# Two early batch units for fields 8 to 11 in place of two late ones for fields 12 to 15, in a pairwise kernel product

### What is the reference?

```python
B, F, E = (512, 32, 64)
e = jnp.stack([tbl_0[ids[:, 0]], ..., tbl_31[ids[:, 31]]], axis=1)   # (512, 32, 64)
row_idx, col_idx = np.triu_indices(32, k=1)                          # 496 pairs
p = e[:, row_idx, :]
q = e[:, col_idx, :]
z = jnp.einsum('bpe,fpe,bpf->bp', p, kernel, q)                      # (512, 496)
h = jnp.concatenate([z, dense_ctx], axis=1)                          # (512, 512)
h = jnp.maximum(h @ W_top1 + b_top1, 0.0)
h = jnp.maximum(h @ W_top2 + b_top2, 0.0)                            # (512, 256)
y = h @ W_top3                                                       # (512, 1)
```

### What was edited?

Quad (4, 5) makes batch units with stages 0 and 1 too, one at the head of the blocks of stage 5 and one at that of stage 6; the four "pairs" blocks of stages 0 and 1 with stages 4 and 5 go; quad (6, 7) makes batch units from stage 12 on, in place of stage 10, and its blocks with stages 10 and 11 become "fold" blocks. So 28 pairs, 32 batch and 52 fold blocks become 24, 32 and 56, and 33 matmul rounds of summing become 32. A batch unit set back this way needs the later of its stages, which the new `stage_of` tells the plan.

```diff
@@ -46,7 +46,9 @@
 QUADS = [(J, J + 1) for J in range(0, NJ, 2)]
 ROW_QUADS = [(4, 5), (6, 7)]
-BATCH_FROM = {(4, 5): 6, (6, 7): 10}
+BATCH_FROM = {(4, 5): 6, (6, 7): 12}
+
+UNITS_BACK = {5: [((4, 5), 0)], 6: [((4, 5), 1)]}
 FOLD_FROM = 9
 WHOLE = [((6, 7), 9)]
@@ -92,6 +94,11 @@
+def stage_of(block):
+
+    return max(block.J, quad_of(block.m)[1]) if block.kind == "batch" else block.J
+
+
 def blocks():
@@ -99,12 +106,15 @@
     out, late, early = [], [], 0
     for J in range(NJ):
         units, groups, single = [], [], []
+        for q, m in UNITS_BACK.get(J, []):
+            units.append([Block("batch", q[0], m, half) for half in range(2)])
+        back = [m for some in UNITS_BACK.values() for q, m in some if J in q]
         for q in QUADS:
             if q[1] < J:
                 whole = J < FOLD_FROM or (q, J) in WHOLE
                 kind = "batch" if BATCH_FROM.get(q, NJ) <= J else "pairs" if whole else "fold"
                 if kind == "pairs":
-                    single += [[Block(kind, m, J)] for m in q]
+                    single += [[Block(kind, m, J)] for m in q if m not in back]
                 else:
                     (units if kind == "batch" else groups).append([Block(kind, q[0], J, half) for half in range(2)])
             elif q[0] < J:
@@ -370,13 +380,13 @@
-        while block[n].J not in turned:
+        while stage_of(block[n]) not in turned:
             while todo[0] not in landed:
                 lookup()
             while len(pending) > 1 and max(pe, can_begin(pending[0])) + SUM_US <= landed[todo[0]]:
                 add_sum()
             turn()
-            if block[n].J in turned:
+            if stage_of(block[n]) in turned:
                 add_sums(max(0, len(pending) - 1), 1)
@@ -384,7 +394,7 @@
-        pe = max(pe, turned[block[n].J], product.get(n - NU, 0)) + BLOCK_US
+        pe = max(pe, turned[stage_of(block[n])], product.get(n - NU, 0)) + BLOCK_US
```

### What did one profiled run look like?

One profiled execution on the slowest core, in us unless ns is written; L12 is line 12 of the kernel. 1 busy time (PEld: TensorE's weight loads), 2 busy tenths in 40 slices (PEclk: granted clock), 3 DMA queues, 4 the chain that ended last, 5 costly groups with the idle time before them and its releaser, 6 DMA issues.

```text
span 213.1 us, 4278 instructions
## 1 busy us (share of the span) xinstructions
PE 206.9 (97%) x1264; PEld 88.5 (42%) x1264; DVE 160.4 (75%) x164; ACT 145.7 (68%) x1057; POOL 118.8 (56%) x126
## 2 busy tenths in 40 slices
PE   7999998999999999999999999999999999999994
PEld 2355543333453535454453444444344333333441
DVE  0697548688888998989999987999899999801000
ACT  0555412101599796999999989999899999921313
POOL 4777877777777777887777787773113231100000
PEclk9999999999999999999999999999999999999999
DMA  5555956145128458399999999999996989600000
GB/s 159 175 168 170 299 119 178 28 94 159 32 42 264 124 134 261 73 193 282 243 272 295 248 285 229 217 233 215 225 200 136 185 173 201 126 0 0 0 0 0
DMA packets 14655, 34.28 MB, mean 161 GB/s; under 512 B 4141, under 2 KB 4401, under 8 KB 14505
## 3 DMA queue, kind: packets, MB, share of 16 engines
q0 software_dynamic: 6816, 16.79, 39.6%
q1 hardware_dynamic: 6152, 15.05, 22.8%
q10 hardware_dynamic: 1664, 2.18, 3.3%
HBM read 16.18 MB, written 0.00 MB: 76 GB/s over the span
## 4 chain that ended last, share of the span: by engine, by line
PE 68%; issue 11%; DVE 9%; DMA 5%; POOL 3%; ACT 2%; ACTq 1%; DVEq 0%
PE u_ps L888 21%; PE z_ps L920 11%; PE u_ps L596 7%; PE u_ps L872 6%; DVE prod L810 5%; DMA gathered<-in_tbl,ids_sb 5%; PE u_ps L843 5%; DVE early L810 3%; PE t_ps L852 3%; PE u_ps L883 3%; PE u_ps L933 2%; PE t_ps L819 2%; PE z_ps L843 2%; PE u_ps L835 2%; PE u_ps L878 2%
## 5 line engine op out<-in xcount | busy, mean ns | idle before, releaser
L739 ACT ACTIVATE early<-early 128x64 f32<-128x64 f32 x512 | 122.4, 246 | 3.8 <-DVE early L810 3.8
L739 ACT ACTIVATION_READ_ACCUMULATOR early<-early 128x1 f32 x512 | 98.2, 192 | 0.0
L889 PE MATMUL u_ps<-factor,k_sb 64*128 64x512 f32 x160 | 79.1, 612 | 0.0
L888 PE MATMUL u_ps<-factor,k_sb 64*128 64x512 f32 x160 | 78.7, 610 | 0.4 <-DVE early L810 0.4
L679 POOL DMA_INDIRECT gathered<-in_tbl,ids_sb x64 | 62.1, 970 | 19.5 <-issue 19.5
L810 DVE TENSOR_TENSOR prod<-u_ps,split 128x1024 f32<-128x1024 f32 x52 | 60.5, 1217 | 3.6 <-PE u_ps L889 2.9
L810 DVE TENSOR_TENSOR prod<-u_ps,factor 128x1024 f32<-128x1024 f32 x40 | 46.4, 1218 | 6.0 <-PE u_ps L889 6.0
L888 PEld LDWEIGHTS u_ps<-factor,k_sb 64*128 64x128 f32 x160 | 26.8, 186 | 44.6 <-issue 42.4
L687 POOL DMA_DIRECT2D prod<-prod x26 | 24.1, 927 | 31.9 <-DVE prod L810 31.4
L679 POOL DMA_INDIRECT quads<-in_tbl,ids_sb x32 | 32.7, 1023 | 12.1 <-issue 9.4
L810 DVE TENSOR_TENSOR early<-u_ps,quads 128x1024 f32<-128x1024 f32 x32 | 37.6, 1217 | 2.2 <-PE u_ps L872 2.2
(11 more groups left out here) (52 smaller groups left out, 133.8 us busy)
## 6 DMA issues: line engine op xcount, KB each, us to landing
prod<-prod POOLq DMA_DIRECT2D x26, 512.0 KB, 5.9
k_sb<-in_kern SPq DMA_DIRECT2D x9, 768.0 KB, 5.7
split<-factor SPq DMA_DIRECT2D x48, 64.0 KB
prod<-in_tbl ACTq DMA_DIRECT2D x8, 224.0 KB
early<-in_hot_ids SPq DMA_DIRECT2D x4, 256.0 KB, 4.4
swapped<-factor SPq DMA_DIRECT2D x8, 128.0 KB, 5.2
gathered<-in_tbl,ids_sb POOLq DMA_INDIRECT x64
w_sb<-in_w SPq DMA_DIRECT2D x1, 1024.0 KB
```

The source lines that it names most:

```text
L739: last = act.activation(one, one, ACT.Copy, accum_out=batch_z[:, 2 * (w % 2) + t, z:z + 1])
L888: pe.matmul(u[:, 0, :], k[0:E, :], factor[0:E, J, :], start=True, stop=True)
L889: last = pe.matmul(u[:, 1, :], k[E:P, :], factor[E:P, J, :], start=True, stop=True)
```

### How fast was the old version?

| | before |
|---|---|
| median of 3 | 215.19 us |
| the profiled execution, its time | 214.88 us |
| its span | 213.1 us |
| TensorE matmul busy | 206.9 us (97%) |
| VectorE busy | 160.4 us (75%) |
| ScalarE busy | 145.7 us (68%) |
| GpSimd busy | 118.8 us (56%) |
| granted TensorE clock | 1.0 |

### Faster or slower?

Slower: a run takes 1.8% more time than it did.

| | before | after |
|---|---|---|
| median, 5 runs each | 215.38 us | 218.99 us (218.71 to 220.9) |
| ratio to before, 95% interval | | 1.0185 (1.0151 to 1.0218) |
| span of the profiled execution | 213.1 us | 219.1 us |
| its mean granted TensorE clock | 1.0 | 0.983 |
| fold transfers of 512 KB | 26 | 28 |

The change costs 3.6 us; whether it is over 2% stays open, as the interval reaches 1.0218. Medians are over all runs of a kernel, ratios leave disturbed ones out, so the two can differ a little. The profiled execution of the changed kernel took 220.9 us, the slowest of its five, at a mean clock of 0.983; three others had 0.992, and one had 1.0 and took 218.71 us. So the sizes read from its trace are at the upper end of what the change costs.

The account below looks back on a forecast made before the run. From 30 to 186 us one TensorE-VectorE chain with 124 unchanged products of 1.15 us bounds the kernel, so only VectorE's idle time can change: 215.2 - 2.0 + 0.3 = 213.5 us, range 211.7 to 215.7 us.

Parts of the forecast that it names:

- TensorE holds VectorE up between 40 and 62 us: VectorE idled 1.82, 0.87, 1.62 and 0.87 us there waiting for TensorE; two sums fewer would win about 2 us.
- The added sum at 90 to 120 us: One sum more (1.00 us) from stages 10 and 11, mostly hidden under a busy VectorE; charged 0.3 us.
- The strongest way to a slower kernel: Two added transfers delay lookups of stages 12 to 14 some 4 us, mostly showing at a turn: about 217.0 us.

### Why was the prediction wrong?

The prediction was 213.5 us, in a range of 211.7 to 215.7 us, with 0.04 for slower by over 2%. The change made the kernel slower, 218.99 us against 215.38 us, ratio 1.0185 (1.0151 to 1.0218).

**The main cause.** The change turns four batch blocks into fold blocks, which adds two fold transfers of 512 KB at 95 to 115 us. There the DMA engines were full already (1.06 and 1.04 of their time at 100 to 120 us), with lookups, matrices, fold transfers and the 1.5 MB of the tower's weights, and the fold transfers issued from 107 us on took 12 to 13 us to land. With two more of them the transfer that the sum ahead of block 71 needs took 14.72 us, where it had taken 11.5 to 12.3 us and had come just in time. That block can't be given its slot of products before this sum has run, TensorE takes its instructions in order, and so it stood for 3.31 us; its clock fell within this wait and was at the lower level for 6.8 us in that execution. Three runs show it. With two fold transfers of the stretch, as many as the change adds, cut to an eighth, and every order kept, the kernel took 216.73 us: 2.3 of the 3.6 us came back in the median, 1.0 to 3.8 us in the single executions. With the added transfers kept and the weights loaded at about 50 us instead, it took 214.67 us (ratio 0.9968), and the awaited transfer landed in 11.8 us. With the weights moved to 138 us the stall moved there with them (a transfer of 12.95 us, a wait of 3.66 us) and the kernel took 220.57 us. Neither load alone makes the full stall; the sum of them in one stretch does. A smaller part is that one sum more falls among the blocks just ahead of this one: four products come 1.4 us later there, with the weights in the stretch or out of it, and 0.6 us later with the two transfers of that sum cut to an eighth.

**Step by step.**

- *TensorE holds VectorE up between 40 and 62 us, and two sums fewer there win 2.0 us.* The mechanism was right, the size too large. By product 20 (product n is VectorE's multiplication for block n), 1.49 us were won (0.74 us late at product 0, 0.75 us early at product 20). Of this 0.85 us was given back at product 32, where the plan now runs two sums in a row (72.04 us, 1.85 us). At product 64 the balance was 1.24 us.
- *The added sum at 90 to 120 us costs 0.3 us, since it hides under VectorE.* This is the step that failed. The matmuls of the sum were priced, and what a sum waits for was not. Where the plan put a sum among the blocks of that stretch, four products came 1.4 us later (a wait of 0.70 us for its transfer and a sum of 1.07 us), and at the sum ahead of block 71 the wait and the clock behind it took 5.8 us, in the profiled execution. A "fold" sum doesn't only take 1.00 us of TensorE; it takes two transfers through the DMA engines, and its slots are free only when they have landed. The sum was made in a stretch where the profile before showed two such transfers taking 12.7 and 13.0 us.
- *The strongest way to a slower kernel: the added megabyte delays the landings by some 4 us, to 217.0 us.* The direction was right: the sum ahead of block 71 ran at 123.54 us against 119.30 us before, 4.2 us later, and both loads together were what stood in the way. That the size is that of the forecast delay is partly luck: 1.8 us of it is that the awaited transfer was issued later (108.77 against 107.00 us), and 2.4 to 3.2 us that it took longer to land. What was wrong is who waits, and the weight that was given to it. It was said that lookups would hold up a turn; no wait for a lookup is in the profile after. The fold transfers themselves hold up a sum. In the kernel before, the sum ahead of block 71 had its transfer just in time (its weight load waited 0.76 us for it), so there was less than 0.8 us of slack behind which 4 us could hide. With so little slack such a delay was a likely case; the prediction left its 217.0 us outside its range, which ended at 215.7 us, and added nothing for it to the sum.
- *Nothing was said of the clock.* With matmuls on zeros put into the wait, the granted clock stayed at 1.0 and the kernel took 218.37 us in place of 218.99 us, in the two traces 2.0 us less. After the empty stretch of 3.3 us the sum took 1.94 us at a granted clock of 0.50, and 1.07 us with the filling. The loss is there without it too: one execution of the changed kernel had it at 1.0 all through and took 218.71 us. The Trainium skill, TensorE: Matmul & The Clock Gate, section "What's actually happening", says that the lower clock is the state of an idle TensorE and that activity releases it. By that rule the trace agrees: the clock fell while TensorE stood, and the filled wait kept it up.

Two explanations fell. One was that only the order had shifted. With the awaited blocks computed two blocks earlier, their transfer was issued at 105.91 us in place of 108.77 us and landed at 123.2 us, nearly as before (17.3 us to land), and the kernel took 219.01 us (by the ratios to the kernel before 1.2 us less than the changed kernel, with overlapping intervals). The other was that the weights alone were at fault: with the weights elsewhere the transfer still took 11.1 to 11.8 us, more than twice the 4.5 us of the first one at 87.53 us, and the kernel before has the same weights in the same place and no such wait of the matmuls.

What is left open: the share of the clock in the median (0.6 to 2.0 us), and what moving the weights would give to the kernel before. So it isn't known whether the change wins anything once the weights are out of the way: 214.67 us is 0.7 us under the kernel before, which had its weights in the full stretch. A form in which the two units of quad (6, 7) turned into folds at stages 13 and 14 instead took 216.2 us (ratio 1.0046, 1.0022 to 1.007): the early gain was there, 1.5 us by product 20, and was lost at 116.88 us to the same crowd of transfers, as the plan ran a sum three blocks earlier than before and it waited 1.59 us.

### What carries over to other kernels?

When work moves from an engine that sums in place to one that sums through transfers, price the transfer by how long its neighbours of the same kind took to land in the stretch where it will run, and look for the instruction that waits for its landing; if that one had its transfer just in time before, as here within 0.8 us, nearly the whole delay will show. The share of busy DMA engines is not enough: at shares near 1 the fold transfers of the kernel before took 4.6 to 8.0 us in one stretch and 12.7 and 13.0 us in another. A gain made ahead of a full stretch is worth only what passes it: first move out of it what has no hurry, as the weights here (1.5 MB, 107 us to about 50 us, 4.3 us less). And an order that was planned with a fixed time to landing (6.5 us in this plan) was wrong by a factor of two in the stretch from 105 to 114 us (13.5 to 15.4 us), and about right in later stretches where the engines were as busy (4.6 to 8.0 us in the kernel before).

### What was not expected of the hardware?

- An earlier issue did not bring an earlier landing in the crowded stretch. Fold transfers of 512 KB each, issued at 97.38, 99.64, 101.90, 106.51 and 108.77 us in the changed kernel, took 9.9, 10.2, 12.5, 13.5 and 14.7 us; issued 2.9 us earlier than the last of these, at 105.91 us, one took 17.3 us and landed at 123.2 us. The weights, issued from another queue after it, seem to be part of what it waited for: with the weights moved out of the stretch a transfer issued at 109.12 us landed at 120.2 us. The Trainium skill, DMA: Bandwidth & Descriptors, section "Issuing engines are not separate DMA queues", says that all issuers' transfers run on the same 16 DMA engines and interleave; the trace agrees in so far as the transfer that was issued ahead of the weights wasn't served ahead of them (17.3 us).
- A stall of 3.3 us cost more than itself: the granted clock was 0.50 for 6.8 us, about 6.1 us of that after the work had come back. While it was, a pair of block matmuls came every 0.85 us in place of every 0.43 us.
